# Two tables for the eight-head edge scores, merged by a maximum in the attention block

## The edit

The eight-head table becomes a list of two tables. Scatters go to them in turn, so that each waits for the scatter two before it. Both are filled with a large negative number from a tile of 160 values for each partition (before: one table with zeros, from a tile of 640). The attention block loads both tables for each tile and takes the larger of both on VectorE before the first head.

```diff
@@ clear_tables
-        for table, filled in ((m.grid, m.zeros), (m.grid1[0], m.floor), (m.grid1[1], m.floor), (m.tokens, m.zeros)):
+        for table, filled in ((m.grid[0], m.floor), (m.grid[1], m.floor), (m.grid1[0], m.floor), (m.grid1[1], m.floor), (m.tokens, m.zeros)):
@@ gat_v2_block
-                grids = [m.grid] if heads == 8 else m.grid1
+                grids = m.grid if heads == 8 else m.grid1
@@ gnn_ffn_kernel
-        m.grid = nc.dram_tensor("grid", (NP * NP, 8), F32).ap()
+        m.grid = [nc.dram_tensor(f"grid_{k}", (NP * NP, 8), F32).ap() for k in range(2)]
```

## What the kernel has to compute

```python
fs = (x @ Ws + bs).reshape(-1, H, D)
fd = (x @ Wd + bd).reshape(-1, H, D)
e = leaky_relu(fs[src] + fd[dst], 0.2)
logits = einsum('ehd,hd->eh', e, attn)
m = segment_max(logits, dst)
ex = exp(logits - m[dst])
alpha = ex / segment_sum(ex, dst)[dst]
out = elu(segment_sum(alpha[:, :, None] * fs[src], dst))
```

## Baseline

| | |
|---|---|
| median of 3 runs | 4140.58 us (4132.22 to 4143.04) |
| profiled execution, its time | 4150.51 us |
| profiled execution, its span | 4148.8 us |
| first gather of the eight-head stage | 142.93 us |
| last scatter of the eight-head stage | 832.86 us |
| first score of its attention block | 875.96 us |
| granted clock of TensorE, mean | 0.862 |

### One profiled run, no edit

One profiled execution on the slowest core, in us unless ns is written; L12 is line 12 of the kernel. 1 busy time (PEld: TensorE's weight loads), 2 busy tenths in 40 slices (PEclk: granted clock), 3 DMA queues, 4 the chain that ended last, 5 costly groups with the idle time before them and its releaser, 6 DMA issues. The chain is left out here.

```text
span 4148.8 us, 44748 instructions
## 1 busy us (share of the span) xinstructions
PE 3063.2 (74%) x13805; PEld 1909.2 (46%) x13923; DVE 1784.9 (43%) x3623; ACT 1276.5 (31%) x2024; POOL 1257.3 (30%) x1150
## 2 busy tenths in 40 slices
PE   4655555446888787846677487987959998889995
PEld 2323222245455444525365255854535555556663
DVE  4577777746366565654473523722120011211111
ACT  0233333234377687710151102721123200000000
POOL 0477777600377777700061002501000000010001
PEclk9876767768999999977889797998979999889998
DMA  7666766632477777725401010021035301045622
GB/s 290 199 193 186 205 191 190 179 152 101 155 234 210 224 218 209 229 87 168 152 17 46 28 69 29 20 73 48 0 103 188 99 23 46 26 154 196 230 101 76
DMA packets 162600, 554.13 MB, mean 134 GB/s; under 512 B 44482, under 2 KB 52034, under 8 KB 156708
## 3 DMA queue, kind: packets, MB, share of 16 engines
q0 software_dynamic: 66864, 275.66, 22.4%
q1 hardware_dynamic: 95604, 276.72, 19.0%
HBM read 560.02 MB, written 63.05 MB: 150 GB/s over the span
## 5 line engine op out<-in xcount | busy, mean ns | idle before, releaser
L804 PE MATMUL psum<-from_hot,to_hot 128*128 128x512 bf16 x2282 | 781.4, 434 | 349.0 <-DVE from_hot L739 334.1
L806 PE MATMUL psum<-from_hot,to_hot 128*128 128x128 bf16 x2400 | 576.6, 240 | 97.8 <-DVE from_hot L739 84.5
L804 PEld LDWEIGHTS psum<-from_hot,to_hot 128*128 128x128 bf16 x2400 | 260.4, 109 | 843.5 <-issue 437.1
L566 PE MATMUL psum<-weights,HT 128*128 128x384 f32 (+7 forms) x1800 | 565.3, 476 | 29.9 <-DVEq L590 14.5
L791 ACT ACTIVATE to_hot<-distance,ones 128x640 bf16<-128x640 f16 x480 | 397.4, 828 | 583.8 <-PE psum L806 576.2
L733 DVE TENSOR_TENSOR summed<-source_rows,target_rows 128x776 f32<-128x776 f32 (+1 forms) x320 | 309.0, 966 | 422.5 <-DMA target_rows<-to_rows,to_row 422.0
L698 POOL DMA_INDIRECT source_rows<-from_rows,from_row x320 | 330.9, 1034 | 501.5 <-POOLq L527 404.5
L566 PEld LDWEIGHTS psum<-weights,HT 128*128 128x128 f32 x1800 | 336.6, 201 | 257.0 <-issue 69.1
L788 ACT ACTIVATE distance<-iota,minus_to 128x640 f16<-128x640 f16 x480 | 390.0, 812 | 183.7 <-PEq L527 183.6
L707 POOL DMA_INDIRECT grid<-score,cell x320 | 363.8, 1137 | 151.4 <-issue 86.6
L901 POOL TENSOR_SCALAR sum_t<-broad,scores 128x640 f32<-128x640 f32 x95 | 180.7, 1909 | 737.7 <-POOLq L1441 634.5
(11 more groups left out here) (357 smaller groups left out, 3870.2 us busy)
## 6 DMA issues: line engine op xcount, KB each, us to landing
gate<-in_L_ffn_w_gate SPq DMA_DIRECT2D x18, 2304.0 KB, 8.6
up<-in_L_ffn_w_up SPq DMA_DIRECT2D x18, 2304.0 KB, 13.6
down<-in_L_ffn_w_down SPq DMA_DIRECT2D x18, 2304.0 KB, 18.7
wl<-in_L_ffn_Wl SPq DMA_DIRECT2D x16, 1536.0 KB, 6.8
weights<-in_L_gnn_W SPq DMA_DIRECT2D x8, 2304.0 KB
log_t<-log_counts SPq DMA_DIRECT2D x50, 320.0 KB, 3.4
weights_turned<-in_L_gnn_W_turned SPq DMA_DIRECT2D x36, 384.0 KB
grid<-zeros SPq DMA_DIRECT2D x5, 2560.0 KB, 22.0
```

The costliest lines, as they stand in the source:

```text
L566: ins = nc.tensor.matmul(m.psum[:, 3 * (u % 2) + c, 0:hi - lo], columns[:, k, t * P:(t + 1) * P], weights[:, j % 2, k, lo:hi], start=(k == ...
L804: nc.tensor.matmul(wide(t), rows, from_hot[:, slot, 0:512], start=first, stop=last)
L806: ins = nc.tensor.matmul(narrow(t), rows, from_hot[:, slot, 512:NP], start=first and t % 4 == 0, stop=last and t % 4 == 3 or last and t == ...
```

## Expected

GpSimd, waiting 50.6 us for earlier scatters, was taken to bound the eight-head scatter stage. Start 22 us lost plus attention block 28 lost less 35 saved gave 15 us slower: 4156 us, between 4132 and 4178.

## Measured

The kernel now needs 1.0% more time.

The changed kernel took 4180.65 us (median of 4 runs, 4168.59 to 4202.83) against 4141.81 us: a ratio of 1.0102, with a 95% interval of 1.0054 to 1.0149. It is slower, as forecast, but by 39 us (about 1%) instead of 15, and above the range of 4132 to 4178 us, in which two of the four runs lie. The span of the profiled execution is 4182.4 us.

A forecast was written before the change was run, and what follows sets the result against it.

The forecast's parts named there:

- The scatters, 35 us saved: Eight-head scatter stage on GpSimd: about 41 us of waits go, some come back, 35 us counted as saved.
- The start of the stage, 22 us lost: Fills before the eight-head stage: two tables in 640-byte pieces at about 340 GB/s start it at about 165, not 143 us.
- The attention block, 28 us lost: Eight-head attention block: five maxima of about 5.4 us, 27 us, less perhaps 5 hidden, plus about 6 for the first load.
- What hides behind TensorE: Early tiles of the attention block: perhaps 5 us of the maxima's 27 us hide behind TensorE.
- The rival that the prediction named (4125 us): Fills at full 412 GB/s, start slips only 9 us, more of the maximum hidden: about 4125 us; chance of faster 0.12.

The follow-up runs named there:

- the fills alone: Changed kernel with both eight-head tables filled but only the first scattered to and loaded: 4159.62 us against 4143.95 us, ratio 1.0039.

## Review

### Why the prediction was too small

The kernel became 39 us slower (4180.65 us against 4141.81; 4202.96 us when measured again), and the main cause is the eight-head attention block, which grew by 52.3 us, from 124.7 to 177.0 us. Of these, 22.5 us are a clock that the prediction did not have: VectorE's new maximum of 5.48 us leaves TensorE idle for 1.9 to 4.0 us once in each tile from the second on, and behind each of these pauses its granted clock was 1.2 instead of 2.4 GHz, for 7 to 24 us of tiles of about 30 us. With TensorE kept at work through most of the pause by 24 transposes that nobody uses, ahead of each tile from the second on, the clock stayed up nearly throughout once it had risen in the second tile, the block took 154.5 us (one trace of each) and the kernel 4167.5 us.

- **The scatters, 35 us saved: right, in part by luck.** The step took the remaining waits from the one-head loop, which already alternates two tables, and let 6 of 41 us come back as waits for scores or at the end of the stage. The stage became 34.4 us shorter in the trace. The composition was different: waits for scatters and scores fell by 46.5 us, and another 10 us went with shorter gaps ahead of the scatters and shorter gathers, but the scatters' own time, which the step left as it was, grew by 22 us.
- **The start of the stage, 22 us lost: right.** It was worked out from the volume of the second table and the rate of the queue with pieces of 640 bytes. The first gather came 24.5 us later. That the rate hangs on the way of filling and not on the volume was shown: with both tables filled from a tile of 640 zeros, in pieces of 2560 bytes, the fills ran at 409 instead of 333 GB/s and the stage began 13.5 us earlier. In the time, the fills alone cost 16 us.
- **The attention block, 28 us lost: wrong, 52.3 us.** The step that failed is the term that priced the maximum by its own length, 27 us, less 5 us hidden behind TensorE, plus 6 us of loading, and put TensorE's clock behind the maximum at nothing. The length itself was right: 5.48 us each, for 5.4 (the prediction does not say how it comes to 5.4; eight times 0.825 us would be 6.6). The Trainium skill (VectorE: DVE Perf Modes, the section on the TRN2 errata) gives (N + 151)/0.96 ns for an fp32 addition of two tensors; taken for the maximum of 5120 elements as well, that is an estimate of 5.49 us, and the trace agrees with 5.48. The first load was right too: the first maximum began 15.0 us after the issue of the first table's load, the first score of the kernel before 8.8 us after. Three runs take the block apart. Without load and maximum it took 124.75 us. With both loads and a maximum over one eighth of the values it took 128.5 us, 3.7 more. With the full maximum and TensorE kept at work it took 154.5 us, 26.1 more; five times the 4.66 us by which the maxima differ are 23.3 of these. The unfilled pauses cost the last 22.5 us, to 177.0; a second trace of the changed kernel took 184.3, 29.8 more than with TensorE kept at work. The first two parts, 29.8 us, are the prediction's 28; the third was not in it.
- **What hides behind TensorE.** The prediction expected TensorE's lead to cover 5 of the 27 us, in the early tiles. While the clock is low the lead is long enough: in the run with both tables filled in pieces of 2560 bytes two tiles at 0.50 throughout took 31.5 us each with the maximum in them, and eight of their (tile, head) units of 3.79 us are 30.3. With the clock up a unit takes 2.2 us and the lead is shorter: at the third maximum TensorE's work ahead lasted 4.0 of the 5.5 us, and it then waited 4.0 us, for the rest of the maximum and for the score and the exponential behind it. What this pause cost beyond the maximum's own length was the clock. The trace of the kernel before had the sign: the block's first tile and part of its second ran at 0.50 of the clock with units of 3.8 us, and the later ones at 1.00 with 2.2 us. The Trainium skill (TensorE: Matmul & The Clock Gate, the section on HAM oscillation) describes this pattern, where a wait between bursts of matmuls starts each burst at the low clock; the trace agrees, with units of 3.8 us behind each pause of 3.5 and 4.0 us.
- **The range.** The rival that the prediction named (4125 us) had the fills run at 412 GB/s and more of the maximum hidden; the fills ran at 333, and with TensorE kept at work 23.3 us of maxima added 26.1 us to the block. No rival on the side of a larger loss was priced. The changed kernel also varies more: its eight runs, 4169 to 4205 us, have a standard deviation of 14 us, 31 runs of the kernel before one of 8. Its block took 177.0 and 184.3 us in two traces, and 190.4 us in the run with fills in pieces of 2560 bytes, where the clock did not rise before the fourth tile. The block's length follows how soon the clock comes back in each tile; what decides that stays open.

Put together, from the traces: 24.5 us later at the start, 34.4 us saved in the scatters, 52.3 us lost in the attention block, 42.5 us in all at the first gather of the one-head stage, and 33.6 us at the end of that execution. The 9 us between lie within the 16 us by which the rest of the kernel varies from trace to trace.

### What to carry to other kernels

Ahead of putting one long operation in the path of a pipelined stage, look at how long TensorE will wait for it, and at the granted clock of the rows on either side: the price is the operation and also the time until the clock is back. A pause can be filled with work for TensorE that nobody uses; the long operation might also be cut into one piece for each unit, which was not tried. And a wait taken away is worth what the stage gains less what the second buffer costs to fill and to merge: here 34 us against 24 and 52.

### What the runs showed of the hardware

- Pauses of 3.50 and 4.02 us took TensorE's granted clock from 1.00 to 0.50 each time, and so did three of 1.89 us; behind them it stayed there for 7 to 27 us, and once to the end of the block. Pauses of 1.43 and 1.70 us left it at 1.00, one of 1.79 us took it to 0.50 for less than 4 us.
- The clock can stay at 0.50 for long though TensorE is nearly always at work: in the run with fills in pieces of 2560 bytes for 84 us from its first work in the block, busy 27.74 of 31 us and 28.57 of 32 us in two tiles in a row, with no pause above 0.9 us.
- Filling DRAM from SBUF in pieces of 640 bytes (a large negative number) ran at 333 GB/s, in pieces of 2560 bytes (zeros) at 409.
- With two tables each scatter took longer to issue on GpSimd: 1232 ns on average instead of 1094, and 1048 with one table in the run of the fills alone. Half of the waits taken away came back in this way; the reason stays open.
